# Statistics of a second normalisation, taken per gathered tile instead of per block

### Which function is being tuned?

```python
x = x + wkv(w, u, layernorm(x), ctx)        # 64 sequences of 64 tokens, 256 channels, float32
h = layernorm(x)                            # the second normalisation
expert, weight = top-1 of 8 experts, softmax over the two best logits of h @ router_w.T
out = x + weight * down_w[expert] @ (silu(gate_w[expert] @ h) * (up_w[expert] @ h))   # inner width 176
```

### What was edited?

Stage 1 no longer takes statistics of the second normalisation: the stored row is 264 instead of 266 numbers wide. In the expert stage VectorE takes mean and variance of each gathered tile, 8 tiles ahead of the step. For the first three tiles ScalarE works out the deviation by Ln and Exp, before it loads its Silu table (that load stood in the routing stage); for the others GpSimd raises variance plus epsilon to the power -0.5, four tiles at a time after a start with 1, 2 and 2 tiles, between its indirect DMAs. Gathers run 12 tiles ahead of the scatter. In stage 1 ScalarE normalises all four quarters of a block where GpSimd had one of them; in the expert stage ScalarE instead of VectorE copies the transposed hidden product out of PSUM.

```diff
-ROW = C + 2 + 8
+ROW = C + 8
+GROUP = 4
+SLOTS = 2 * GROUP
...
 # GpSimd
-            def normalise_last(t):
...
             def gather(n):
-                wait(pool, ng_ready[n % 4], n // 4)
+                wait(pool, six3_ready, n - SLOTS + 1)
...
+            def inverse_root(a, b, count):
+                pool.wait_ge(var3_ready, count)
+                nc.gpsimd.tensor_tensor(rstd3[:, a:b], var3[:, a:b], half_power[:, 0:b - a], ALU.pow)\
+                    .then_inc(rstd3_ready, 1)
...
-            LEAD = 7
+            LEAD = 12
+            pool.wait_ge(half_ready, 1)
             for n in range(LEAD):
                 gather(n)
+                if n == 6:
+                    inverse_root(3, 4, 1)
+                if n == 7:
+                    inverse_root(4, 6, 2)
+                if n == 9:
+                    inverse_root(6, 8, 3)
             for n in range(TILES):
                 if n + LEAD < TILES:
                     gather(n + LEAD)
+                g = (n + 6) // GROUP
+                if n % GROUP == 2 and g < GROUPS:
+                    a = GROUP * (g % 2)
+                    inverse_root(a, a + min(GROUP, TILES - GROUP * g), g + 2)
                 scatter(n)
 # ScalarE
-            def ln2(t):
...
-            def rstd2(t):
...
-                for j in range(JT - 1):
+                for half in range(2):
+                    for j in (2 * half, 2 * half + 1):
...
-            nc.scalar.preload_act_table(ACT.Silu)
...
+            def first_rstd(k):
+                act.wait_ge(mv3_ready, k + 1)
+                nc.scalar.activation(lnv3[:, k:k + 1], mv3[:, k, 1:2], ACT.Ln, bias=kc[:, K_EPS:K_EPS + 1])\
+                    .then_inc(lnv3_ready, 1)
+                act.wait_ge(lnv3_ready, k + 1)
+                nc.scalar.activation(rstd3[:, k:k + 1], lnv3[:, k:k + 1], ACT.Exp, scale=-0.5).then_inc(rstd3_act, 1)
+            def evacuate_h(t):
...
             def step3(t, s, odd, pair):
                 if live(s, 2):
                     evacuate3(ahead(t, 2))
                 if live(s, 1):
                     silu(ahead(t, 1))
+                evacuate_h(t)
+            first_rstd(0)
+            first_rstd(1)
             evacuate3((0, 0))
+            first_rstd(2)
+            nc.scalar.preload_act_table(ACT.Silu)
             evacuate3((0, 1))
             silu((0, 0))
 # VectorE
-            def stats2_half(t, q):
...
-            def stats2_join(t):
...
+            def moments(t, odd, pair):
+                i, k = t
+                at, n = GROUP * odd + k, 4 * i + k
+                wait(dve, xg_in[at], 16 * (pair + 1))
+                wait(dve, mv3_ready, n - SLOTS + 1)
+                vec.bn_stats(six3[:, at, :], rows_of(t)[:, 0:C]).then_inc(six3_ready, 1)
...
+            def join(t, odd):
+                at = GROUP * odd + t[1]
+                vec.bn_aggr(mv3[:, at, :], six3[:, at, :]).then_inc(mv3_ready, 1)
+            def with_eps(a, b, upto_tile, read=0):
+                wait(dve, mv3_ready, upto_tile + 1)
+                wait(dve, rstd3_ready, read)
+                vec.tensor_scalar_add(var3[:, a:b], mv3[:, a:b, 1], EPS).then_inc(var3_ready, 1)
...
+            FIRST_MOMENTS = {0: (6,), 1: (7, 8), 2: (9, 10), 3: (11,)}
+            def step3(t, s, odd, pair):
+                if s is None or s >= 4:
+                    new = [(ahead(t, 8), odd, pair + 1)] if live(s, 8) else []
+                else:
+                    new = [((n // 4, n % 4), n // 4 % 2, n // 8) for n in FIRST_MOMENTS[s]]
                 if live(s, 3):
-                    normalise3(ahead(t, 3))
+                    normalise3(ahead(t, 3), odd if t[1] == 0 else 1 - odd)
                 if live(s, -2):
                     finish(back(t, 2, 4))
+                for tile, half, nth in new:
+                    moments(tile, half, nth)
                 if live(s, 1):
-                    hidden(ahead(t, 1))
-                evacuate_h(t)
+                    hidden(ahead(t, 1), new)
+                for tile, half, _ in new:
+                    join(tile, half)
+                if s == 1:
+                    with_eps(6, 8, 7)
+                if s == 3:
+                    with_eps(0, GROUP, 11, 1)
...
-            for s in range(3):
-                normalise3((0, s))
+            for s in range(ACT_TILES):
+                moments((0, s), 0, 0)
+                joinable((0, s))
+                join((0, s), 0)
+                normalise3((0, s), 0)
+            moments((0, 3), 0, 0)
...
+            with_eps(3, 4, 3)
+            moments((1, 0), 1, 0)
...
             hidden((0, 0))
+            moments((1, 1), 1, 0)
...
+            with_eps(4, 6, 5)
             run_tiles(dve, step3)
```

More of the change, by code:

```diff
@@ L31 @@
 ROUNDS = (TILES + 3) // 4
-ROW = C + 2 + 8
-MEAN, RSTD, TOP = C, C + 1, C + 2
+ROW = C + 8
+TOP = C
+GROUP = 4
+SLOTS = 2 * GROUP
+GROUPS = (TILES + GROUP - 1) // GROUP
 PAD_ID = 2 * TOK
@@ L139, in build @@
         nmr1 = two("nmr1", [P, JT])
-        six2 = two("six2", [P, JT, 6])
-        lnv2 = two("lnv2", [P, JT])
         logit = sb("logit", [P, NT, E])
@@ L183, in four @@
             return [sb(f"{name}{k}", shape, dt) for k in range(4)]
+        six3 = sb("six3", [P, SLOTS, 6])
+        mv3 = sb("mv3", [P, SLOTS, 2])
+        var3 = sb("var3", [P, SLOTS])
+        lnv3 = sb("lnv3", [P, GROUP])
+        rstd3 = sb("rstd3", [P, SLOTS])
+        half_power = sb("half_power", [P, GROUP])
         ng = four("ng", [P, C])
@@ L209, in build @@
             "const_in", "wu_in", "rw_in", "wgu_in", "wdn_in"))
-        fills_ready, decay_ready = (sem(n) for n in ("fills_ready", "decay_ready"))
+        fills_ready, decay_ready, half_ready = (sem(n) for n in ("fills_ready", "decay_ready", "half_ready"))
         setup_v, exp_wu_ready, diag_ready, rwt_tr, rwt_ready = (sem(n) for n in (
@@ L223, in build @@
             "rows_ready", "rows_read", "logit_ready", "logit_read"))
-        six2_ready, mv2_ready, lnv2_ready, rstd2_ready = (sems(n, 2) for n in (
-            "six2_ready", "mv2_ready", "lnv2_ready", "rstd2_ready"))
         route_v, hot_ready, rank_ready, lo_ready, at_hi_ready, num_hi_ready = (sem(n) for n in (
@@ L230, in build @@
             "off_lo_ready", "off_sq_ready", "at_lo_dve", "at_lo_act", "id_ready", "table_ready", "word_ready"))
-        xg_in, ng_ready, ngt_tr, ngt_ready, gu_ready, sg_ready, hh_ready = (sems(n, 4) for n in (
-            "xg_in", "ng_ready", "ngt_tr", "ngt_ready", "gu_ready", "sg_ready", "hh_ready"))
+        xg_in = sems("xg_in", SLOTS)
+        six3_ready, mv3_ready, var3_ready, lnv3_ready, rstd3_act, rstd3_ready = (sem(n) for n in (
+            "six3_ready", "mv3_ready", "var3_ready", "lnv3_ready", "rstd3_act", "rstd3_ready"))
+        ng_ready, ngt_tr, ngt_ready, gu_ready, sg_ready, hh_ready = (sems(n, 4) for n in (
+            "ng_ready", "ngt_tr", "ngt_ready", "gu_ready", "sg_ready", "hh_ready"))
         z_ready = sems("z_ready", 4)
@@ L263, in ahead @@
             i, k = t
-            return (i, k + n) if k + n < 4 else (i + 1, k + n - 4)
+            return (i + (k + n) // 4, (k + n) % 4) if k + n >= 4 else (i, k + n)
+        ACT_TILES = 3
         def run_blocks(step, first, last):
@@ L276, in run_tiles @@
             for s in range(8):
-                step((s // 4, s % 4), s)
-            with eng.Fori(0, (whole - 3) // 2) as two_rounds:
-                for i in (two_rounds * 2 + 2, two_rounds * 2 + 3):
+                step((s // 4, s % 4), s, s // 4, 0)
+            with eng.Fori(0, (whole - 5) // 2) as two_rounds:
+                for odd, i in enumerate((two_rounds * 2 + 2, two_rounds * 2 + 3)):
                     for k in range(4):
-                        step((i, k), None)
-            for s in range(4 * (whole - 1), TILES):
-                step((s // 4, s % 4), s)
+                        step((i, k), None, odd, two_rounds + 1)
+            for s in range(4 * (whole - 3), TILES):
+                step((s // 4, s % 4), s, s // 4 % 2, s // 8)
         LO_DVE, LO_ACT = ((0, 7), (7, 14), (14, 21)), ((21, 27), (27, 32))
@@ L344, in store @@
                 i, h = t
-                wait(sp, rstd2_ready[h], i + 1)
+                wait(sp, rows_read[h], 2 * i + 2)
                 wait(sp, logit_read[h], i + 1)
@@ L415, in step @@
                     weigh(back(t, 1, 2))
-                if active(s, 0):
-                    normalise_last(t)
                 if active(s, 2):
@@ L439, in gather @@
             def gather(n):
-                wait(pool, ng_ready[n % 4], n // 4)
+                wait(pool, six3_ready, n - SLOTS + 1)
                 pool.indirect_dma_start(
                     out=xg[:, n, :], out_offset=None, in_=scratch,
-                    in_offset=bass.IndirectOffsetOnAxis(ap=get_id[:, n:n + 1], axis=0)).then_inc(xg_in[n % 4], 16)
+                    in_offset=bass.IndirectOffsetOnAxis(ap=get_id[:, n:n + 1], axis=0)).then_inc(xg_in[n % SLOTS], 16)
+            def inverse_root(a, b, count):
```

(110 more changed lines are left out.)

### What does the profiler show before the change?

The page is one execution under the profiler, slowest core; times in us unless marked ns, Lnnn a source line. Parts: engine busy times, 40 slices in busy tenths (PEclk is TensorE's granted clock), DMA queues, the critical chain, the costliest instruction groups (busy, mean ns, idle before and its releaser), DMA issues.

```text
span 225.1 us, 3706 instructions
## 1 busy us (share of the span) xinstructions
PE 174.8 (78%) x824; PEld 124.8 (55%) x825; DVE 165.1 (73%) x511; ACT 103.1 (46%) x271; POOL 145.3 (65%) x144
## 2 busy tenths in 40 slices
PE   0349789689798988603189999999999999999930
PEld 0233475556667548402146777777777776776720
DVE  3897999999999798799436667666777676666620
ACT  2578679596967973238023323232323232232200
POOL 1294997978888672051471777777777777777550
PEclk9999999696978898555559999999999999999985
DMA  6688669497875854032041233333332333333200
GB/s 200 200 278 297 219 202 314 125 339 206 302 245 170 253 149 140 4 113 84 24 119 51 71 96 100 106 93 102 104 95 73 107 108 95 106 94 77 73 11 0
DMA packets 20727, 31.19 MB, mean 139 GB/s; under 512 B 2558, under 2 KB 14342, under 8 KB 20712
## 3 DMA queue, kind: packets, MB, share of 16 engines
q1 hardware_dynamic: 16520, 21.27, 29.1%
q0 software_dynamic: 3744, 9.51, 14.4%
q10 hardware_dynamic: 448, 0.23, 0.4%
HBM read 22.45 MB, written 9.47 MB: 142 GB/s over the span
## 4 chain that ended last, share of the span: by engine, by line
DVE 30%; PE 25%; issue 16%; POOL 15%; DMA 6%; ACT 4%; POOLq 1%; SPq 1%; DVEq 0%; ACTq 0%
POOL shared L441 10%; PE bank L770 8%; DVE sv L884 6%; POOL out L447 5%; DVE sk L884 5%; DMA shared<-x_rows,get_id 5%; DVE six L864 4%; PE bank L790 3%; PE bank L659 3%; DVE six L922 3%; PE bank L674 2%; DVE yt L894 2%; PE bank L684 2%; PE bank L746 2%; PE bank L696 2%
## 5 line engine op out<-in xcount | busy, mean ns | idle before, releaser
L770 PE MATMUL bank<-wgu,ngt 128*128 x156 | 54.9, 476 | 0.1
L447 POOL DMA_INDIRECT out<-ob,put_id x39 | 39.8, 1021 | 18.8 <-issue 11.6
L441 POOL DMA_INDIRECT shared<-x_rows,get_id x39 | 38.1, 978 | 19.3 <-issue 9.4
L790 PE MATMUL bank<-wdn,hht 88*128 x156 | 40.1, 380 | 0.0
L1051 DVE TENSOR_SCALAR ng<-shared 128x256 f32 (+1 forms) x39 | 18.9, 484 | 20.5 <-DMA shared<-x_rows,get_id 20.2
L618 ACT ACTIVATE ngt<-bank 128x256 f32<-128x256 f32 x39 | 15.0, 384 | 41.1 <-PE bank L746 41.0
L770 PEld LDWEIGHTS bank<-wgu,ngt 128*128 128x128 f32 x156 | 27.6, 196 | 9.9 <-issue 1.9
L696 PE MATMUL bank<-kc,shared 128*128 128x128 f32 x64 | 13.5, 379 | 20.3 <-ACT shared L548 20.3
L625 ACT ACTIVATE sg<-bank 128x176 f32<-128x176 f32 x39 | 12.4, 318 | 35.0 <-PE bank L770 35.0
L790 PEld LDWEIGHTS bank<-wdn,hht 88*128 88x128 f32 x156 | 26.5, 190 | 2.4 <-issue 0.2
L1062 DVE TENSOR_TENSOR hh<-bank,sg 128x176 f32<-128x176 f32 x39 | 13.1, 335 | 16.6 <-ACT sg L625 16.4
(11 more groups left out here) (102 smaller groups left out, 299.3 us busy)
## 6 DMA issues: line engine op xcount, KB each, us to landing
x_rows<-row SPq DMA_DIRECT2D x8, 532.0 KB, 3.9
shared<-ctx_t SPq DMA_DIRECT2D x8, 512.0 KB, 5.5
shared<-x_t SPq DMA_DIRECT2D x8, 512.0 KB, 4.6
shared<-x SPq DMA_DIRECT2D x7, 512.0 KB, 3.5
wgu<-gate_up_t SPq DMA_DIRECT2D x8, 352.0 KB, 6.0
wdn<-down_t SPq DMA_DIRECT2D x8, 176.0 KB
shared<-x_rows,get_id POOLq DMA_INDIRECT x39, 2.8
out<-ob,put_id POOLq DMA_INDIRECT x39, 2.5
```

What stands on the lines that cost most here:

```text
L441: pool.indirect_dma_start(out=xg[:, n, :], out_offset=None, in_=scratch, in_offset=bass.IndirectOffsetOnAxis(ap=get_id[:, n:n + 1], axis=0 ...
L447: pool.indirect_dma_start(out=out, out_offset=bass.IndirectOffsetOnAxis(ap=put_id[:, n:n + 1], axis=0), in_=ob[n % 4][:, :], in_offset=Non ...
L770: last = nc.tensor.matmul(gu_ps[k % 2][:, 0:2 * I], ngt[k][:, g, :], wgu_flat[:, g, bass.ds(at, 2 * I)], start=(g == 0), stop=(g == G - 1))
L790: last = nc.tensor.matmul(o_ps[k % 2][:, 0:C], hht[k][:, a, :], wdn_flat[:, a, bass.ds(at, C)], start=(a == 0), stop=(a == 1))
```

### What were the times without the change?

| what | us |
|---|---|
| time, median of 3 (lowest, highest) | 228.37 (227.07, 229.68) |
| the profiled execution's own time, and its span | 227.52, 225.1 |
| busy from 40 to 60 us (stage 1): TensorE, VectorE, ScalarE, GpSimd | 17.22, 19.59, 15.66, 16.68 |
| busy from 160 to 200 us (expert stage): the same | 39.80, 27.54, 12.65, 30.80 |
| starts of two successive down products in the chain of waits (L790) | 126.73, 129.22 |
| first gather starts, last gather starts | 109.49, 204.17 |

### What was predicted before the run?

GpSimd was taken to bound the expert stage: from 109.49 less 4, 64 DMAs of 1.30, nine powers of about 0.5 and 4 us waiting put the last gather at 197.5, span 232; forecast 233 us, range 225 to 240.

### Faster or slower?

Slower: a run takes 6.0% more time than it did.

The changed kernel took 242.09 us (median of 4, 241.17 to 244.87) against 227.87 us before: a ratio of 1.060, 95% interval 1.050 to 1.070. One of the first four runs of the changed kernel (244.87 us) fell in a slower state of the chip and is left out of the ratio. The profiled execution has a span of 239.3 us against 225.1.

The account below looks back on a forecast made before the run.

Parts of the forecast that it names:

- GpSimd's list sets the pace: Expert stage: gather and scatter with gaps take GpSimd 2.61 us a tile, TensorE alone needs 2.49; the change adds powers.
- the 4 us of waiting in the start: Expert stage start: the power for tiles 6 and 7 waits for gather 8, gathers 10 and 11 for that power.
- the time behind the last gather: Expert stage: gather at 197.5 us, landing 201.3, then 0.9 of VectorE, seven tiles of 2.49 and 12.3 to the end.
- about 0.5 us: Expert stage, GpSimd: estimated length of each of nine powers ahead of the last gather.
- about 3 us to reach the end of the stage: Stage 1: about 2.2 us of some 9.3 per block leave VectorE; ScalarE and TensorE come next, so about 3 us arrive.
- the first gather 4 us sooner: End of routing: stage 1's about 3 us plus 0.67 and 0.38 us of statistics gone start the first gather about 4 sooner.
- the sum's 232: Whole kernel: predicted span of 232 us against 225.1, from the last gather's landing at 201.3 and the work after it.
- The strongest way to the other side: Stage 1 follows VectorE down nearly fully, 8 us won with routing, little waiting in the start: 224 us; faster by over 1%: 0.2.

### Why was the prediction wrong?

The side was right, the size was not: forecast were 233 us with 240 as the upper end, measured 242.09.

**The main cause of the slowdown is the powers on GpSimd.** This engine is taken up by two indirect DMAs per tile, 2.61 us a tile with their gaps, close to the 2.49 us of TensorE's work, and the change puts eleven powers into the same list. Without them, all else as changed, the time fell from 242.1 to 229.8 us and the expert stage from 128.9 to 116.1, against 115.6 before. With eight of them alone in the kernel before, the time rose from 227.4 to 235.5 us. Of the 12.8 us in the expert stage, 5.2 arise before the gather of tile 12, where three small powers (0.57, 0.82 and 0.82 us) also wait 3.2 us in all for VectorE's variances, while the gathers behind them wait too; 5.9 arise between the gather of tile 12 and the last, where six powers of 1.05 us stand; the rest, 1.6, is the difference behind the last gather, 34.2 us against 32.6.

**Right: that GpSimd's list sets the pace.** With the powers in it, it does: VectorE waited for them for 19.2 us between 135 and 210 us. Without them it does not: TensorE was then busy for 40.00 of 40 us, and the chain of waits ran along it alone. Also right were the 4 us of waiting in the start; 3.2 were measured.

**Right by luck: the time behind the last gather.** The prediction said that the last gather is wanted earlier than before, because VectorE takes the moments 8 tiles ahead; it put 34.4 us between the start of that gather and the end of the span (197.5 to about 232), and 34.2 were measured. But the path was another one. VectorE did not wait for that gather: it took its tile's moments at 209.68 us without idling before. What it waited for, 2.55 us long, was the power for tiles 32 to 35, which stands right behind the gather in GpSimd's list and holds up the normalisation of tile 32 (VectorE's timeline after: start us, duration us, what, [idle before]):

```profile
207.18 0.41 DVE L1073 TENSOR_SCALAR ng<-shared,mv,rstd 128x256 f32<-128x256 f32 x1 [2.55 <-POOL rstd L446]
...
209.68 0.42 DVE L1039 BATCH_NORM_STATS2 six<-shared 128x6 f32<-128x256 f32 x1
```

And with the powers taken out, the moments could be taken 4 ahead instead of 8 without a change in time (229.3 against 229.8 us), so no run shows a price of the look-ahead itself.

**Mis-sized: the power.** The prediction took "about 0.5 us" for each, an estimate with no row behind it. Six of the nine before the last gather took 1.05 us and three 0.57 to 0.82, in all 8.5 us instead of 4.5, less some saved gaps; first to last gather took 94.65 us instead of 92.0.

**The step that failed: taking statistics off VectorE brings "about 3 us to reach the end of the stage", and the first gather 4 us sooner.** In the two traces compared the first gather came 1.0 us later, and in four traces of kernels with this stage 1 it came between 108.71 and 112.04 us, against 109.49 and 109.60 with the old one: nothing like 4 us sooner in any. That is 5.0 of the 7.3 us by which the span (239.3) exceeds the sum's 232; 4.1 of them are stage 1's, whose end came 1.1 us later instead of 3 sooner. The prediction named ScalarE as next in line behind VectorE, busy for 15.66 of 20 us, and counted on 3 us all the same. What the runs show instead: the chain of waits of stage 1 moved from VectorE to ScalarE, where the added quarter (0.6 us per block) sits in it. Of the chain between 40 and 71.5 us, 25.5 us were VectorE's and 2.1 ScalarE's before; after, 22.0 are ScalarE's and none VectorE's. With that quarter given back to GpSimd, the first gather came 3.0 us sooner and the time was 3.3 us shorter (3.7 by the ratios to before, 1.0525 and 1.0686, intervals apart), both kernels timed side by side. The last 23 us of the stage, from the last block's normalisation to the routing stage's first scan, were hardly to be had this way (23.3 us before, 23.8 after): in the chain of before 19.5 of them are TensorE's and 0.9 VectorE's. Why the first 71 us still do not follow the relief of VectorE beyond about 1.3 us is open.

The 1.05 us of statistics that left the routing stage were nearly all given back: from the scan behind the expert counts to the last of the row indices it took 14.4 us before and 14.2 after, since the first of VectorE's three comparisons now meets GpSimd's work (last section).

The forecast itself stood about 1.5 us under what its own sum says: a span of 232 us goes with a time of about 234.5, as the profiled execution of before took 2.4 us more than its span.

**The strongest way to the other side** supposed that stage 1 follows VectorE down nearly fully. It fell with the same step.

### What carries over to other kernels?

An engine that issues indirect DMAs without a pause has no room for small arithmetic, however few the elements: price a moved operation as its whole length on the engine that paces the stage (here 0.96 of 1.06 us were paid), and test the price by putting it alone into the old kernel. Work taken off a full engine wins only what the next chain allows, and one of the engines next in line should not get more work in the same change; its busy share alone did not tell this: ScalarE was busy for 15.66 of 20 us before, and the chain of waits moved to it.

### What did the hardware show unexpectedly?

A power of 128x4 elements on GpSimd takes 1.05 us, of 128x2 0.82 and of 128x1 0.57, while an addition of 128x512 takes 1.27. Start to start it is nearly as much: in the kernel before with eight powers put in and nothing else changed, gather to scatter is 1.29 us without a power and 2.25 with one (139.87 to 142.12), 0.96 more.

VectorE and GpSimd held each other up in the routing stage. Operations on the sorting table, of before and then of after (duration ns min/median/max, first and last start us):

```profile
L1025 DVE TENSOR_TENSOR at_lo<-iota_b,lo_b x3: 1078/1079/1079, 103.6 to 105.6; 128x896 bf16<-128x896 bf16 x3
L431 POOL TENSOR_TENSOR at_lo<-iota_b,lo_b x2: 1470/1969/2468, 98.4 to 99.9; 128x768 bf16<-128x768 bf16 x1, 128x640 bf16<-128x640 bf16 x1
```

```profile
L1012 DVE TENSOR_TENSOR at_lo<-iota_b,lo_b x3: 1078/1079/2134, 103.4 to 106.5; 128x896 bf16<-128x896 bf16 x3
L429 POOL TENSOR_TENSOR at_lo<-iota_b,lo_b x2: 2462/2540/2617, 99.6 to 102.1; 128x768 bf16<-128x768 bf16 x1, 128x640 bf16<-128x640 bf16 x1
```

The first of GpSimd's two operations took 1.47 us before, mostly beside VectorE's statistics, and 2.62 after, beside VectorE's two-input operations on bf16; the second took 2.47 and 2.46, beside such operations both times. So GpSimd ends at 104.60 instead of 102.35, and the first of VectorE's three comparisons, started at 103.4, takes 2.13 us instead of 1.08, as if it had waited until about 104.6. The Trainium skill, SBUF — State Buffer, section "Who interferes with whom", says that a VectorE instruction with two inputs in SBUF contends with a GpSimd instruction that reads SBUF, that one with a single input does not (outside its 2-port perf modes), and that the shared ports are held by an exclusive lock. The traces agree on the contention: 2.13 us beside GpSimd's comparison for VectorE's two-input operation, 1.47 us for GpSimd's beside the statistics, which have one input. That the cause is a lock, no run here shows.
